# A recommendation tower: the first row numbers made by TensorE, a ring of 24 masks, waits by chunk and small products in half units

### What does this kernel compute?

```python
e = jnp.stack([tbl_f[ids[:, f]] for f in range(26)], axis=1)          # tables of 1000 to 125000 rows of 128
combined = jnp.concatenate([dense[:, None, :], e], axis=1)              # 2048 x 27 x 128
interactions = jnp.einsum('bfd,bgd->bfg', combined, combined)
iu, ju = jnp.triu_indices(27, k=1)
z = jnp.concatenate([dense, interactions[:, iu, ju]], axis=1)           # 128 + 351
h = jnp.concatenate([z, dense], axis=1)                                 # 607
h = jnp.maximum(h @ W_top1 + b_top1, 0.0)                               # 512
h = jnp.maximum(h @ W_top2 + b_top2, 0.0)                               # 256
y = h @ W_top3
```

### What does the change do?

- The row numbers of the first ten selections (PE_PAIRS = 5 pairs) are made on TensorE: a small DMA brings the ten lists of ids to partitions 1 to 10, partition 0 holds ones, and a product with a small matrix `pick` gives each partition the id minus its base, in PSUM, once for VectorE and once for ScalarE. `row_numbers` on ScalarE and the broadcast loads of ids start with pair 5, and have two buffers where they had four.
- The ring of masks has 24 slots where it had 20; all eight masks of a block's feature 4 are made before the folds, where it was four, and three of feature 5 before `pairs_T_rest`.
- `select` waits for masks in steps of four chunks (STEP), where it waited for all of the table.
- The pair products are issued in halves of a unit, where it was quarters. Between the halves lie two pieces of layer 2, pairs of transpose groups, and whole selections.
- ScalarE makes the first row numbers of a block ahead of the copies of selections 0 to 3.
- In the last block VectorE folds the two tiles one after the other, in 52 transposes of half the size, the first 26 as soon as the first tile's products are there.
- GpSimd's gathers of tile 1 wait until `pick` was copied, those of tile 2 until the ten lists are done.

```diff
--- before.py
+++ after.py
...
@@ -34,15 +34,18 @@
 GROUPS_DVE = [1, 3]
 SLOTS = 3
 
-RING = 20
-AHEAD = 4
-
-ID_BUFS = 4
+RING = 24
+
+STEP = 4
+
+
 PAIRS = NS * (BATCH // 256) // 2
+PE_PAIRS = (NS + 1) // 2
+ID_BUFS = 2
 
 ACT_CHUNKS = 2
 
-SHIFTS = [(8, 0), (10, 0), (8, 6), (8, 7), (10, 8), (10, 9)]
+SHIFTS = [(8, 0), (10, 0), (0, 6), (0, 7), (0, 8), (0, 9)]
 UNIT = 16
 UNITS = BLOCK // (4 * UNIT)
 QUADS = TILE // 4
@@ -66,6 +69,8 @@
 
 SEL_AT = [(0, 0), (0, 1), (2, 0), (0, 0), (2, 0), (0, 0), (2, 0), (0, 0), (2, 0)]
 ID_BANKS = [1, 3]
+
+ID_BANKS_ACT = [5, 6]
 GRAM_BANKS = [4, 5, 6, 7]
 TR_BANKS = [[7, 4, 7, 4, 7], [7, 6, 7, 6, 7]]
 PT_BANKS = [4, 5, 6]
...
@@ -165,6 +172,15 @@
         WEIGHTS_END = early + 8 * HID1 + 4 * NK * HID1 + 4 * M1 * HID2
         assert WEIGHTS_END <= early + 8 * NK * BLOCK + 8 * M1 * BLOCK
 
+
+        FIRST = 2 * PE_PAIRS
+        pick_at = rows_at + (SLOTS - 1) * NL * DIM * 4
+        pick_raw = at("pick_raw", [1 + FIRST, FIRST, P], fp32, rows_at + NL * DIM * 4)
+        pick_r = at("pick_r", [1 + FIRST, FIRST, P], f32r, pick_at)
+        first_i = at("first_i", [1 + FIRST, BLOCK], i32, pick_at + 4 * FIRST * P)
+        first_r = at("first_r", [1 + FIRST, BLOCK], f32r, pick_at + 4 * FIRST * P + 4 * BLOCK)
+        assert 4 * FIRST * P + 8 * BLOCK <= NL * DIM * 4
+
         apart = at("apart", [P, ACT_CHUNKS, BLOCK], fp32, y_at)
 
         ps = ctx.enter_context(nc.psum_tensor("ps", [P, 8, 512], fp32))
...
@@ -219,11 +241,15 @@
 
             return (i // NS) * ALL_CHUNKS + AT[KEPT[i % NS]] + c
 
+        def hot_number(i, c):
+
+            return chunk_number(i, c) - ACT_CHUNKS * min(i, NS)
+
         def first_pair(n):
 
-            return (n * NS + 6) // 2 if n else 0
-
-        def by_act(n, j):
+            return (n * NS + 6) // 2 if n else PE_PAIRS
+
+        def by_act(n):
 
             return n == 0
 
@@ -265,14 +291,11 @@
 
             def load_ids(k):
                 sp.dma_start(ids_i[0:ROWS_P, k % ID_BUFS, :],
-                             ids_kept_v[k:k + 1, :].broadcast_to([ROWS_P, 2 * BLOCK])).then_inc(s_ids[k % ID_BUFS], 16)
+                             ids_pairs_v[k:k + 1, :].broadcast_to([ROWS_P, 2 * BLOCK])).then_inc(s_ids[k % ID_BUFS], 16)
 
             def more_ids(k0, k1):
                 for k in range(k0 + ID_BUFS, min(k1 + ID_BUFS, PAIRS)):
-                    sp.wait_ge(s_idp, k - ID_BUFS + 1)
-                    if 2 * (k - ID_BUFS) < NS:
-
-                        sp.wait_ge(s_apart, min(2 * (k - ID_BUFS) + 2, NS))
+                    sp.wait_ge(s_idp, k - ID_BUFS + 1 - PE_PAIRS)
                     load_ids(k)
 
             def load_raw(i):
@@ -282,22 +305,23 @@
                     sp.dma_start(raw[i][p0:p1], table[p0:p1]).then_inc(s_raw[i], 16)
 
             sp.dma_start(idx[:, 0, :], ids_v[:, 0]).then_inc(s_idx0, 16)
+            sp.dma_start(pick_raw[:, :, :], pick).then_inc(s_pick, 16)
+            sp.wait_ge(s_ones, 1)
+            sp.dma_start(first_i[1:, :], ids_lists_v[0:FIRST]).then_inc(s_first, 16)
+            load_raw(0)
             sp.dma_start(shift[:, :], shifts).then_inc(s_shift, 16)
-            load_ids(0)
-            load_raw(0)
             sp.dma_start(idx[:, 1:, :], ids_v[:, 1:]).then_inc(s_idx, 16)
             load_raw(1)
-            load_ids(1)
             load_dense(0)
             sp.dma_start(ident[:, :], identity).then_inc(s_ident, 16)
             for i in range(2, NS):
                 load_raw(i)
-                if i < ID_BUFS:
-                    load_ids(i)
+            sp.wait_ge(s_pick_r, 1)
             load_dense(1)
+            for k in range(PE_PAIRS, PE_PAIRS + ID_BUFS):
+                load_ids(k)
             sp.dma_start(w3_sb[:, :], w3).then_inc(s_bias, 16)
             sp.dma_start(b2_sb[:, :], b2).then_inc(s_bias, 16)
-            load_dense(2)
             sp.wait_ge(s_lo, EARLY_RAWS)
             sp.dma_start(w1d[:, 0, :], w1[0:P, :]).then_inc(s_w1d, 16)
             sp.dma_start(w1d[:, 1, :], w1[P + PAIR_ROWS:, :]).then_inc(s_w1d, 16)
@@ -305,6 +329,8 @@
                 sp.dma_start(w1p[0:n, k, :], w1[P + row:P + row + n, :]).then_inc(s_w, 16)
             sp.dma_start(w1p[BIAS_ROW:BIAS_ROW + 1, NK - 1, :], b1).then_inc(s_w, 16)
             sp.dma_start(w2_raw[:, :, :], w2.rearrange("(m p) n -> p m n", p=P)).then_inc(s_w2, 16)
+            sp.wait_ge(s_idp_pe, PE_PAIRS)
+            load_dense(2)
             for n in range(BLOCKS):
                 pair0, pair1 = first_pair(n), first_pair(n + 1)
                 more_ids(pair0, pair0 + 2)
@@ -314,7 +340,7 @@
                         load_dense(t + SLOTS)
                     if t % 2 == 0:
                         more_ids(pair0 + 2, pair1 - 1)
-                more_ids(pair1 - 1, pair1)
+                more_ids(max(pair0 + 2, pair1 - 1), pair1)
                 if n >= 1:
                     sp.wait_ge(s_y, n)
                     sp.dma_start(out_v[n - 1], y[:, (n - 1) % 2]).then_inc(s_out[(n - 1) % 2], 16)
@@ -330,6 +356,11 @@
                     pool.wait_ge(s_idx0, 16)
                 if t == 1:
                     pool.wait_ge(s_idx, 16)
+                if t == 1:
+                    pool.wait_ge(s_pick_r, 1)
+                if t == SLOTS - 1:
+
+                    pool.wait_ge(s_idp_pe, PE_PAIRS)
                 for g, cols in enumerate(GROUPS):
                     if t >= SLOTS:
                         pool.wait_ge(s_tr, tile_groups(t - SLOTS, g))
@@ -351,12 +382,9 @@
 
             def row_numbers(k):
 
-                act.wait_ge(s_ids[k % ID_BUFS], 16 * (k // ID_BUFS + 1))
-                if k == 0:
-                    act.wait_ge(s_shift, 16)
-                if k >= 2:
-
-                    act.wait_ge(s_hot, 2 * k - 2)
+                act.wait_ge(s_ids[k % ID_BUFS], 16 * ((k - PE_PAIRS) // ID_BUFS + 1))
+
+                act.wait_ge(s_hot, hot_number(2 * k - 2, 0))
                 c0, c1 = (CHUNKS[KEPT[i % NS]] for i in (2 * k, 2 * k + 1))
                 bank = ID_BANKS[k % 2]
                 if c0 == c1:
@@ -372,14 +400,14 @@
                 chunks = CHUNKS[KEPT[j]]
                 q = chunk_number(j, chunks - ACT_CHUNKS)
                 half = slice((j % 2) * BLOCK, (j % 2 + 1) * BLOCK)
+                act.wait_ge(s_idp_pe, j // 2 + 1)
                 if j:
                     act.wait_ge(s_hot_act, j)
                 else:
-                    act.wait_ge(s_ids[0], 16)
                     act.wait_ge(s_shift, 16)
                 for c in range(ACT_CHUNKS):
-                    last = shifted(apart[0:ROWS_P, c, :], ids_i[0:ROWS_P, j // 2 % ID_BUFS, half], ACT.Abs,
-                                   chunks, chunks - ACT_CHUNKS + c)
+                    last = shifted(apart[0:ROWS_P, c, :], ps[0:ROWS_P, ID_BANKS_ACT[j // 2 % 2], half], ACT.Abs,
+                                   0, chunks - ACT_CHUNKS + c)
                 last.then_inc(s_apart, 1)
                 act.wait_ge(s_apart, j + 1)
                 if q + ACT_CHUNKS > RING:
@@ -456,11 +484,13 @@
                     act.wait_ge(s_out[n % 2], 16 * (n // 2))
                 nc.scalar.copy(y[:, n % 2], ps[0:1, M3_BANK, 0:BLOCK]).then_inc(s_y, 1)
 
-            row_numbers(0)
+            act.wait_ge(s_pick, 16)
+            nc.scalar.copy(pick_r[:, :, :], pick_raw[:, :, :]).then_inc(s_pick_r, 1)
+            act.wait_ge(s_first, 16)
+            nc.scalar.copy(first_r[:, :], first_i[:, :]).then_inc(s_first_r, 1)
             split_table(0)
             last_masks(0)
             split_table(1)
-            row_numbers(1)
             last_masks(1)
             split_table(2)
             for n in range(BLOCKS):
@@ -472,23 +502,20 @@
                         if j + 3 < NS:
                             split_table(j + 3)
                         select_out(0, j)
-                        if j % 2 and j < 8:
-                            row_numbers((j + 3) // 2)
+                        if j == 7:
+                            row_numbers(PE_PAIRS)
                         if j + 2 < NS:
                             last_masks(j + 2)
                         if 3 <= j < 3 + NG:
                             groups_out(0, j - 3)
-                    row_numbers(6)
+                    row_numbers(PE_PAIRS + 1)
                     split_weights()
                     groups_out(1, 0, 1, 2, 3, 4)
                     dense_T_out(0)
+                else:
+                    row_numbers(pair)
                     for j in range(4):
-                        select_out(1, j)
-                else:
-                    if n >= 2:
-                        for j in range(4):
-                            select_out(n, j)
-                    row_numbers(pair)
+                        select_out(n, j)
                     pairs_T_out(n - 1)
                     select_out(n, 4)
                     h1_out(n - 1, 0, M1_BANKS[0])
@@ -559,26 +586,24 @@
                 dve.wait_ge(s_fixed, 2)
                 dve.sem_inc(s_fixed, 1)
 
```

(138 more changed lines are left out.)

### Where does the old version spend its time?

How to read it: one execution, slowest core, us unless ns; L and a number is a source line. 1 busy time by engine, 2 the same in 40 slices (tenths; PEclk the granted TensorE clock), 3 DMA queues, 4 the chain that set the end, 5 groups by cost and what they waited for, 6 DMA issues and landing times.

```text
span 406.6 us, 14441 instructions
## 1 busy us (share of the span) xinstructions
PE 347.1 (85%) x6256; PEld 313.8 (77%) x6256; DVE 300.4 (74%) x908; ACT 179.5 (44%) x298; POOL 263.7 (65%) x276
## 2 busy tenths in 40 slices
PE   0426809889999999999999999999989999999957
PEld 0325808778978898889978997889778997899656
DVE  0646838879968996889878995899679978894251
ACT  3436938624542454244444444145424443344412
POOL 5777777777777777777777777777777777200000
PEclk9965868899999999999999999999999999999978
DMA  7997645324333333233332333243323322100000
GB/s 149 244 239 195 177 139 137 86 55 104 89 88 81 80 84 92 75 80 95 99 89 62 91 92 87 55 104 85 92 81 79 86 54 57 27 2 2 5 2 0
DMA packets 20999, 35.95 MB, mean 88 GB/s; under 512 B 7655, under 2 KB 10351, under 8 KB 20936
## 3 DMA queue, kind: packets, MB, share of 16 engines
q0 software_dynamic: 8704, 17.84, 19.5%
q1 hardware_dynamic: 12232, 17.19, 14.5%
HBM read 35.01 MB, written 0.01 MB: 86 GB/s over the span
## 4 chain that ended last, share of the span: by engine, by line
PE 68%; DVE 14%; DMA 6%; ACT 5%; issue 5%; SPq 2%; ACTq 0%
PE ps L676 16%; PE ps L729 14%; PE ps L677 14%; PE ps L713 12%; PE ps L698 8%; DVE onehot L573 7%; DVE pairs L607 5%; DMA ids_i<-in_ids_kept 4%; DMA raw<-in_tbl 3%; PE ps L763 2%; PE ps L777 1%; ACT ps L350 1%; SPq L282 1%; DVE pairs_T_lo L537 1%; ACT X L346 1%
## 5 line engine op out<-in xcount | busy, mean ns | idle before, releaser
L338 POOL DMA_INDIRECT rows<-in_tbl,idx x272 | 263.5, 969 | 84.9 <-issue 80.5
L573 DVE TENSOR_SCALAR onehot<-ps 125x256 fp32r<-125x256 f32 x590 | 201.2, 414 | 9.9 <-ACT ps L350 8.0
L676 PE MATMUL ps<-onehot,table_hi 125*128 125x256 f32 x608 | 162.5, 302 | 43.3 <-DVE onehot L573 18.7
L676 PEld LDWEIGHTS ps<-onehot,table_hi 125*128 125x128 f32 x608 | 121.0, 199 | 50.9 <-issue 28.3
L677 PE MATMUL ps<-onehot,table_lo 125*128 125x256 f32 x608 | 155.1, 291 | 0.0
L677 PEld LDWEIGHTS ps<-onehot,table_lo 125*128 125x128 f32 x608 | 121.3, 199 | 0.0
L413 ACT COPY X<-ps 128x256 f32<-128x256 f32 x72 | 48.3, 694 | 120.6 <-PE ps L677 68.6
L713 PE MATMUL ps<-X 128*32 128x26 f32 x4096 | 58.1, 195 | 6.6 <-issue 4.3
L713 PEld LDWEIGHTS ps<-X 128*32 128x32 f32 x4096 | 45.7, 111 | 23.3 <-issue 14.2
L534 DVE COPY X<-ps 128x512 f32<-128x512 f32 x28 | 33.5, 1195 | 37.5 <-PE ps L698 37.5
L346 ACT COPY X<-ps 128x384 f32<-128x384 f32 (+1 forms) x52 | 54.5, 1056 | 12.7 <-PE ps L698 11.0
(11 more groups left out here) (54 smaller groups left out, 286.1 us busy)
## 6 DMA issues: line engine op xcount, KB each, us to landing
ids_i<-in_ids_kept SPq DMA_DIRECT2D x36, 250.0 KB
rows<-in_tbl,idx POOLq DMA_INDIRECT x272
raw<-in_tbl SPq DMA_DIRECT2D x7, 448.0 KB
raw<-in_tbl SPq DMA_DIRECT2D x2, 560.0 KB
rows<-in_dense SPq DMA_DIRECT2D x16, 64.0 KB, 3.2
w1d<-in_w SPq DMA_DIRECT2D x2, 256.0 KB, 5.7
w_raw<-in_w SPq DMA_DIRECT2D x1, 512.0 KB, 13.7
w1p<-in_w SPq DMA_DIRECT2D x2, 246.0 KB
```

What stands on the lines that cost most here:

```text
L338: nc.gpsimd.indirect_dma_start(out=rows[:, t % SLOTS, GATHERED.index(col), :], out_offset=None, in_=tables[col - 1], in_offset=bass.Indire ...
L573: made = nc.vector.tensor_scalar(onehot[0:ROWS_P, q % RING, :], ps[0:ROWS_P, ID_BANKS[i // 2 % 2], half], float(c), None, ALU.is_equal)
L676: nc.tensor.matmul(selected(j), table_hi[0:ROWS_P, AT[f] + c, :], hot, start=c == 0, stop=False)
```

### How fast was the old version?

| | |
|---|---|
| median of 3 runs | 411.98 us (411.71 to 412.4) |
| the profiled execution | 408.39 us, span 406.6 us, mean granted clock 0.95 |
| PE busy | 347.1 us, 85% of the span |
| VectorE busy | 300.4 us, 74% |
| GpSimd busy | 263.7 us, 65% |
| ScalarE busy | 179.5 us, 44% |
| chain that ended last | PE 68%, DVE 14%, DMA 6%, ACT 5%, issue 5%, SPq 2% |

### What was predicted before the run?

TensorE was taken to bound steady blocks, and the chain of loads, ScalarE and masks feeding it the first block. 412 less 9 (start), 7 (steady blocks, net) and 1.5 (tail) gave 394.5 us, range 388 to 402.

### Faster or slower?

Change in run time: -8.1%.

The changed kernel takes 378.29 us (377.21 to 379.11 in four runs), the kernel before 411.85 us beside it (409.46 to 412.4); the ratio is 0.9194, with a 95% interval of 0.9151 to 0.9237.

A forecast was written before the change was run, and what follows sets the result against it.

The forecast's parts named there:

- the start: First block: taking broadcast id loads off the path and bringing tables earlier, partly overlapping, was counted as 9 us.
- the price of the broadcast loads of ids: Start: about 1 MB less ahead of the tables, at 240 GB/s an estimated 4 us.
- The wait for the fifth list: Start: ScalarE waits 12.8 us for broadcast ids, 6.9 at once for the fifth list, while TensorE idles; the change removes it.
- the two gains overlap: Start: gains from the id waits and the earlier tables overlap in part, leaving 9 us.
- TensorE at a low clock would then set the pace: Start: once the waits shrink, TensorE at a low clock sets the pace, within the 9 us counted.
- The sum behind the start: Steady blocks and tail: net 7 us and 1.5 us, counted as 8.5.
- Masks: Steady blocks: larger ring, masks ahead of folds and waits by chunk take nearly all mask waits, 5.5 us over seven blocks.
- Half units: Steady blocks: about six fewer switches between small and large products a block, 0.6 us a block, 4 us in all.
- A switch: Steady blocks: each saved switch between small and large products on TensorE is worth 0.07 to 0.19 us.
- The new waits for ScalarE's and VectorE's copies: Steady blocks: second and third transpose groups wait more for copies, costing 0.3 us a block, 2.5 us in all.
- the case that ends slower: TensorE starves on copies every block, held tile 2 gathers keep GpSimd late, table loads eat the start's gain: 415 us; slower 0.03.
- The last folds: Tail: folds take 3.7 us after the last product; half of them move ahead, saving 1.5 us.

### Why was the prediction wrong: the start was sized by bytes?

**The main cause of the measured 33.6 us is the start of the kernel.** With nothing but the new start the kernel took 386.9 us against 411.2 us before, 24.3 us less, and the first block's folds began at 64.0 us, as with the whole change (64.1), where they began at 86.8 us before. I had given the start 9 us.

**The step that failed is the price of the broadcast loads of ids.** I took them for 1 MB ahead of the tables, divided by 240 GB/s and got 4 us. Put back into the changed kernel, with nobody using what they bring, they cost 13.4 us (391.7 against 378.3 us) and held the fifth table's cast back from 21.5 to 35.9 us, 14.4 us. What they cost is not their bytes: cut into pieces of 112 and 13 partitions, the same loads cost 2.1 us (380.4 us), and the cast came at 24.1 us. The four loads had 125 partitions in one piece each, while every table is loaded in pieces of 112 and 13. The traces show the DMA engines' mean busy share at about full in all of these kernels from 20 to 30 us (1.04 to 1.05), and 226 to 260 GB/s, so what was late was not the traffic as a whole but a part of a given table.

The semaphore events of the traces show which part. Each of the four whole loads reports its landing by 5 signals, a piece of 112 partitions by 16 and one of 13 by 13. With the whole loads put back, 19 of the fifth table's 29 signals had come by 21.5 us, and the last ten, five for each of its two pieces, came between 34.9 and 35.8 us. Without the loads its last signal came at 18.9 us, and with the loads in pieces at 24.0 us. The reading is that a load of 125 partitions in one piece goes through five of the 16 engines, and that a table behind it is complete only when these five have come to it.

The Trainium skill says in "DMA: Bandwidth & Descriptors", under "Why a DMA increments its semaphore by 16 and not by 1", that a load issued by SyncE is spread over the largest number of engines up to 16 that divides the outermost dimension, that these are the lowest-numbered ones, and that each of them adds one to the semaphore. An estimate from that page is 5 engines for 125 partitions, 16 for 112 and 13 for 13. The traces agree with that rule, with 5, 16 and 13 signals; the engines' numbers no run here shows.

Five signals for 125 partitions make 25 partitions for each. In the first 40 us of the kernel with the loads back, the packets of 2 KB have a median of 139 ns, so 25 of them are an estimated 3.5 us a load. The first five tables had one, one, two, three and four of the loads ahead of them, an estimated 3.5, 3.5, 7.0, 10.4 and 13.9 us; their last parts landed 2.9, 3.3, 7.2, 12.7 and 16.9 us later than in the changed kernel, so the partitions on one engine account for most of the delay, and for all of it up to the third table.

**The wait for the fifth list was right, and added to the rest.** ScalarE waited 12.8 us for lists of ids before, 6.9 us of it for the fifth, whose load stood behind the weights. With the loads back, but the row numbers made on TensorE from a small load, the first folds came at 79.5 us and not at 86.8: 7.3 us that are not the tables'. ScalarE's work stands at the same times in both kernels up to the copy at 50.8 us; then it waited 6.9 us for the fifth list in the kernel before, and worked on without a wait to 59 us in the other. From the timeline of the kernel before:

```profile
50.80 0.67 ACT L413 COPY X<-ps 128x256 f32<-128x256 f32 x1
58.37 0.87 ACT L350 ACTIVATE ps<-ids_i,shift 125x256 f32<-125x256 int32 x2 [6.90 <-DMA ids_i<-in_ids_kept]
```

I had let the two gains overlap; they stood one behind the other, since the late tables held the first selections and the fifth list the last two.

**That TensorE at a low clock would then set the pace held for a short stretch only.** The low clock was mostly a result of the waits. From 30 to 40 us the granted clock was 0.50 before (its level of 1.2 GHz), behind a stretch of 10 us in which TensorE was busy for 3.3 us, and a matmul of a selection started every 0.21 us. These stretches in the kernel before (engines' busy us, then clock, DMA share, GB/s):

```profile
20.00:30.00 10.00, 3.28 (x16) 3.08 (x15) 4.40 (x8) 3.26 (x5) 7.56 (x9) 0.67 1.04 241
30.00:40.00 10.00, 5.65 (x25) 5.42 (x26) 6.33 (x15) 6.23 (x12) 7.87 (x8) 0.50 0.73 193
```

After, TensorE was busy for 9.6 us from 20 to 30 us, from 30 to 40 us the clock was 1.00 (2.4 GHz), and matmuls started every 0.12 us. ScalarE and VectorE set the pace there instead, with 9.9 us of 10 busy each. Only ahead of that does the chain of the changed kernel run through TensorE, from 14.4 to 21.7 us, with a matmul every 0.21 us, though the profile gives the granted clock as 1.00 there. It seems to have cost little: with the new start alone that slow pace lasted to 27 us and not to 22, and the first folds came at the same 64.0 us.

**The sum behind the start was near, by terms that were not.** From the first folds to the end the profiled span lost 7.6 us (319.8 to 312.2), where I had 8.5, and the medians with and without these parts differ by 8.6 us (386.9 against 378.3).

- Masks, forecast at 5.5 us: the 4.9 us in which TensorE waited for them between 87 and 350 us are gone. But neither the larger ring nor the waits by chunk is needed for it: with a ring of 20 the kernel took 378.4 us, with waits for all of a table's masks 378.2 us, and in both the list has no such wait. With both taken away, and with ScalarE's order, the quarters and the last folds of before as well, it was 5.0 us again. So either of the two may be enough, or it is ScalarE's making the row numbers ahead of four copies, or the half units, which both kernels kept; that was not taken apart.
- Half units, forecast at 4 us less 2.5 us for new waits: with quarters the kernel took 378.7 us, so the net is nil within the scatter. A switch is worth what I said, and more where layer 2 lies between: two quarters with three products behind each took 0.38 + 0.55 + 0.38 + 0.55 = 1.86 us before, a half with six takes 0.70 + 0.91 = 1.61 us after. But between 87 and 350 us five pauses of up to 1.4 us stand in the rows of small products, 3.8 us in all, where the kernel before has one of 1.3 us. That the longer rows bring them is not shown: with the new start alone, and so with quarters, there were four, 2.8 us in all. The new waits for ScalarE's and VectorE's copies that I feared stayed at 1.4 us in these blocks.
- GpSimd, which I named only for the case that ends slower, comes to hold some middle blocks: the chain runs through its gathers for 16% of the span, and TensorE once waits 1.2 us for one. A gather starts every 1.25 us, 34 of them in a block, 42.5 us, and the blocks after take 41.5 to 44.5 us. It cost little so far: with the broadcast loads put back the first folds came 15.4 us later, TensorE then waited for no gather, and from the first folds to the end that kernel took 311.1 us where the changed one took 312.2.
- The last folds, forecast at 1.5 us: the 26 transposes that stayed behind the last product, of half the size, still took 3.5 us where the full ones took 3.9; one of 128x32 took 216 ns and one of 128x64 took 224 (medians). That is about 0.5 us. The tail from their start to the end did become 1.5 us shorter (17.7 to 16.2 us), and that is luck: the rest of it came mostly from the 36 matmuls of layer 1 behind it, which took 5.1 us where they took 6.1, at a granted clock of 0.83 where it was 0.68.

### What carries over to other kernels?

Price a load in a queue by its fullest DMA engine, not by its bytes: look at how many partitions it has, cut a count like 125 into a piece of 16 times something and a rest, and suspect such a load whenever the table behind it is late while the DMA engines look busy. A small, early part of a kernel with low busy shares can hold more than all the tuned blocks behind it, since waits there can stand one behind the other; add gains up by their place in the chain, and let two overlap only where the chain shows that they do. When several parts of a change remove the same wait, undoing one at a time shows none of them; undo them together as well.

### What did the runs show of the hardware?

- Four loads of 125 partitions by 2 KB, which nobody waited for, made the last part of a table behind them land at 35.8 us and not at 18.9 us; in pieces of 112 and 13 partitions they made it 24.0 us. The cast of that table came 14.4 and 2.6 us later (35.85 and 24.06 against 21.49 us).
- A load of 125 partitions in one piece reported its landing by 5 signals, one of 112 by 16, one of 13 by 13. The table behind such loads had all but ten of its 29 signals 13 us before the last ten came.
- VectorE's transposes hardly gain from half the size: 128x64 had a median of 224 ns, 128x32 one of 216 ns; 25 in a row took 3.68 and 3.24 us.
- Rows of small products on TensorE have pauses of up to 1.4 us that no semaphore explains: between 87 and 350 us five in the changed kernel, one in the kernel before, four with the new start alone, two with quarters. Their cause stays open.
- GpSimd started an indirect gather of 128 rows every 1.25 us in every kernel, 0.95 us busy and 0.30 us between, whatever the rest did. An estimate from that: 272 of them take some 340 us, and the kernel cannot end before that and the last block's work. The last one began at 346.6 us.
